# Adding the causal mask in VectorE's score maximum instead of in a TensorE matmul

### Which function is being tuned?

```python
x = x + 0.5 * ffn(layernorm(x), ...)
x = x + attn(layernorm(x), w_q, w_kv, w_dense)
x = x + 0.5 * ffn(layernorm(x), ...)

# attn, SCALE = 128 ** -0.5
q = einsum('bsh,he->bse', x, w_q).reshape(b, sq, 4, 4, 128)
k, v = split(einsum('bsh,he->bse', x, w_kv), 2, axis=-1)      # each (b, sk, 4, 128)
scores = einsum('bqgpd,bkgd->bgqpk', q, k) * SCALE
scores = where(causal, scores, -inf)
probs = softmax(scores, axis=-1)
ctx = einsum('bgqpk,bkgd->bqgpd', probs, v).reshape(b, sq, 2048)
return einsum('bse,eh->bsh', ctx, w_dense)
```

### What does the change do?

The mask matmul is gone, and the third matmul of each score product signals the scores. `causal` is a new fp32 tile of 128 x 512: zeros, and in its last 128 columns -1e30 above the diagonal. VectorE's reduction becomes a `tensor_tensor_reduce`: it adds scores and mask row, scales by -1, writes the masked, negated scores to the SBUF tile `expo`, and accumulates their minimum, the negative maximum, in `s_bias`. ScalarE's exponential then reads `expo`, not PSUM, and writes it in place with scale -1. So a score bank is free again after VectorE's operation (`s_max`), not after the exponential (`e_done`), and the wait for the old contents of `expo` (`normalised`) has moved from ScalarE to VectorE, with a `nop` behind it (`settle`).

```diff
--- before.py
+++ after.py
@@ -32,6 +32,7 @@
 NORM_MIN = 1e-12
 SCALE = float(H) ** -0.5
 MASKED = -1e30
+BIGGEST = 3e38
 
 QKV = 3 * H
 OG = E // 2
@@ -984,6 +985,7 @@
         s_bias = sb("score_neg_max", [P, 2, QT])
         p_sum = sb("prob_sum", [P, 2, QT])
         p_rsum = sb("prob_rsum", [P, 2, QT])
+        causal = sb("causal_row", [P, SEQ])
         expo = sb("exponentials", [P, PROB_COLS])
         prob = sb("probs", [P, PROB_COLS])
         pT = sb("probsT", [P, HL, PT_COLS], F32R)
@@ -996,7 +998,7 @@
         dn = [ps("dense0"), ps("dense1")]
 
         stats_done, mv_done, var_done, rstd_done, z_done = sem("stats"), sem("mv"), sem("var_eps"), sem("rstd"), sem("z")
-        zeroed = sem("zeroed")
+        zeroed, causal_done = sem("zeroed"), sem("causal")
         pj_ready, pj_hi, pj_lo = sem("pj_ready"), sem("pj_hi"), sem("pj_lo")
         s_ready, s_max, e_done, r_done = sem("s_ready"), sem("s_max"), sem("exp"), sem("rsum")
         wide_done, p_done = sem("wide_prob"), sem("prob")
@@ -1079,12 +1081,11 @@
                     pe.wait_ge(pj_lo, use_of(b, ("q", h)) + 1)
                     pe.wait_ge(pj_lo, use_of(b, ("k", h // PER)) + 1)
 
-                reach(pe, e_done, QT * n + turn_of(i) - 1)
+                reach(pe, s_max, QT * n + turn_of(i) - 1)
                 width = max(i + 1, 2) * P
-                product(sc[i % 2][:, 0:width], lambda a: qT[:, h % 2, a, i * P:(i + 1) * P],
-                        lambda c: kT[:, h // PER, c, 0:width], True, False)
-                pe.matmul(sc[i % 2][:, i * P:(i + 1) * P], m.ident_bf[:], m.mask[:], start=False, stop=True,
-                          skip_group_check=True).then_inc(s_ready, 1)
+                mm = product(sc[i % 2][:, 0:width], lambda a: qT[:, h % 2, a, i * P:(i + 1) * P],
+                             lambda c: kT[:, h // PER, c, 0:width], True, True)
+                mm.then_inc(s_ready, 1)
 
             def turn(u, i):
                 _, h, n = u
@@ -1198,8 +1199,15 @@
             def score_max(u, i):
                 _, h, n = u
                 dve.wait_ge(s_ready, QT * n + turn_of(i) + 1)
-                dve.tensor_reduce(s_bias[:, h % 2, i:i + 1], sc[i % 2][:, 0:(i + 1) * P], AX.X, ALU.max,
-                                  negate=True).then_inc(s_max, 1)
+                if isinstance(n, int) and n == 0:
+                    dve.wait_ge(causal_done, 2)
+
+                normalised(dve, n - 1, i)
+                settle(dve)
+                at, width = PROB_AT[i], (i + 1) * P
+                dve.tensor_tensor_reduce(expo[:, at:at + width], sc[i % 2][:, 0:width], causal[:, SEQ - width:],
+                                         -1.0, BIGGEST, ALU.add, ALU.min,
+                                         s_bias[:, h % 2, i:i + 1]).then_inc(s_max, 1)
 
             def prob_rsum(u, i):
                 _, h, n = u
@@ -1299,11 +1307,9 @@
             def exponential(u, i):
                 _, h, n = u
                 act.wait_ge(s_max, QT * n + turn_of(i) + 1)
-
-                normalised(act, n - 1, i)
                 at, width = PROB_AT[i], (i + 1) * P
-                act.activation(expo[:, at:at + width], sc[i % 2][:, 0:width], ACT.Exp, bias=s_bias[:, h % 2, i:i + 1],
-                               accum_out=p_sum[:, h % 2, i:i + 1]).then_inc(e_done, 1)
+                act.activation(expo[:, at:at + width], expo[:, at:at + width], ACT.Exp, bias=s_bias[:, h % 2, i:i + 1],
+                               scale=-1.0, accum_out=p_sum[:, h % 2, i:i + 1]).then_inc(e_done, 1)
 
             def normalise(u, i):
                 _, h, n = u
@@ -1379,6 +1385,10 @@
                     ln_rstd(b + 1, h - 8)
 
 
+            pool.memset(causal[:], 0.0).then_inc(causal_done, 1)
+            pool.wait_ge(causal_done, 1)
+            pool.affine_select(out=causal[:, SEQ - P:], in_=causal[:, SEQ - P:], compare_op=ALU.is_ge, fill=MASKED, base=0,
+                               pattern=[[-1, P]], channel_multiplier=1).then_inc(causal_done, 1)
             for half in range(HL):
                 at = 3 * PT_STEP + 2 * P
                 pool.memset(as_f32(pT[:, half, at:at + P]), 0.0).then_inc(zeroed, 1)
```

### What did one profiled run look like?

The page is one execution under the profiler, slowest core; times in us unless marked ns, Lnnn a source line. Parts: engine busy times, 40 slices in busy tenths (PEclk is TensorE's granted clock), DMA queues, the critical chain, the costliest instruction groups (busy, mean ns, idle before and its releaser), DMA issues. The chain is left out here.

```text
span 3054.6 us, 54540 instructions
## 1 busy us (share of the span) xinstructions
PE 2843.2 (93%) x16740; PEld 2551.8 (84%) x16740; DVE 2212.7 (72%) x5940; ACT 975.2 (32%) x2688; POOL 522.1 (17%) x1426
## 2 busy tenths in 40 slices
PE   4999999999958999999999999999679999999998
PEld 3899999999946888888878787888569999999997
DVE  3788888888865767676767676766458888888887
ACT  2111111111015666565656565656321111111110
POOL 2222322222210000000000000000022322222331
PEclk9999999999979999999999999999779999999999
DMA  3200000000020000000000000000120000000000
GB/s 85 82 1 0 1 1 1 0 1 1 1 69 1 1 1 1 2 1 2 1 2 1 2 1 2 2 1 1 47 64 1 7 7 7 0 7 7 7 0 15
DMA packets 42851, 33.36 MB, mean 11 GB/s; under 512 B 2657, under 2 KB 41569, under 8 KB 42593
## 3 DMA queue, kind: packets, MB, share of 16 engines
q1 hardware_dynamic: 42592, 30.44, 3.3%
HBM read 26.24 MB, written 4.19 MB: 10 GB/s over the span
## 5 line engine op out<-in xcount | busy, mean ns | idle before, releaser
L379 PE MATMUL ffn_ring<-ffn_mix_weights,ffn_yT 128*128 128x384 f32 x6144 | 1271.4, 348 | 77.8 <-DVE ffn_mix_weights L601 66.5
L379 PEld LDWEIGHTS ffn_ring<-ffn_mix_weights,ffn_yT 128*128 128x128 f32 x6144 | 1094.5, 193 | 136.9 <-DVE ffn_mix_weights L601 68.3
L542 DVE SCALAR_TENSOR_TENSOR ffn_mix_sums<-ffn_ring,ffn_w,ffn_mix_sums 128x384 f32<-128x384 f32 x896 | 550.0, 615 | 265.4 <-PE ffn_ring L379 249.6
L430 PE MATMUL ffn_ring<-ffn_out_weights,ffn_avT 128*128 128x512 f32 x1536 | 440.0, 397 | 3.7 <-POOL ffn_avT L807 3.7
L1201 DVE TENSOR_REDUCE attn_score_neg_max<-attn_scores 128x1 f32<-128x512 f32 (+3 forms) x512 | 246.8, 482 | 240.8 <-PE attn_scores L1086 240.2
L1053 PE MATMUL attn_scores<-attn_kT,attn_qT 128*128 128x256 f32 (+2 forms) x1536 | 343.9, 332 | 11.7 <-issue 10.2
L430 PEld LDWEIGHTS ffn_ring<-ffn_out_weights,ffn_avT 128*128 128x128 f32 x1536 | 283.5, 189 | 29.5 <-POOL ffn_avT L807 4.9
L1305 ACT ACTIVATE attn_exponentials<-attn_scores,attn_score_neg_max 128x512 f32<-128x512 f32 (+3 forms) x512 | 269.3, 526 | 106.4 <-DVE attn_score_neg_max L1201 106.4
L557 DVE SCALAR_TENSOR_TENSOR x<-ffn_ring,ffn_w_out,x 128x256 f32 (+1 forms) x512 | 247.5, 483 | 49.7 <-PE ffn_ring L430 18.8
L1053 PE MATMUL attn_ctx<-attn_probsT,attn_v 128*128 128x256 f32 (+2 forms) x1536 | 275.5, 328 | 4.5 <-DVE attn_probsT L1221 4.0
L1221 DVE TENSOR_TENSOR attn_probsT<-attn_turned,attn_probsT 128x512 fp32r<-128x512 f32 (+3 forms) x512 | 247.7, 484 | 36.1 <-ACT attn_probsT L1320 35.7
(11 more groups left out here) (135 smaller groups left out, 3087.2 us busy)
## 6 DMA issues: line engine op xcount, KB each, us to landing
x<-in_L_attn_x_dram SPq DMA_DIRECT2D x8, 512.0 KB, 7.4
ffn_weight_stage<-in_L_ffn_q_proj_dram SPq DMA_DIRECT2D x32, 128.0 KB, 2.1
ffn_weight_stage<-in_L_ffn_k_proj_dram SPq DMA_DIRECT2D x32, 128.0 KB, 2.4
ffn_weight_stage<-in_L_ffn_v_proj_dram SPq DMA_DIRECT2D x32, 128.0 KB, 2.4
ffn_weight_stage<-in_L_ffn_o_proj_dram SPq DMA_DIRECT2D x16, 256.0 KB, 2.6
out_dram<-x SPq DMA_DIRECT2D x8, 512.0 KB, 3.3
attn_weight_stage<-in_L_attn_w_q_dram SPq DMA_DIRECT2D x4, 512.0 KB, 8.2
attn_weight_stage<-in_L_attn_w_dense_dram SPq DMA_DIRECT2D x4, 512.0 KB, 10.1
```

The costliest lines, as they stand in the source:

```text
L379: last = pe.matmul(bank[:, 0:QKV], yT[:, t % 2, h, k * P:(k + 1) * P], wm[:, e, wh, k], start=(n == 0), stop=(n == 3 * CK - 1))
L430: last = pe.matmul(bank[:], avT[:, t % 2, h], wo[:, g, wh], start=(i == 0), stop=(i == 2))
L542: dve.scalar_tensor_tensor(into, bank[:, 0:QKV], w[:, t, e:e + 1], into, ALU.mult, ALU.add).then_inc(mix_done, 1)
```

### What were the times without the change?

| what | before |
|---|---|
| median of 3 executions (lowest to highest) | 3055.77 us (3053.77 to 3057.39) |
| span of the profiled execution | 3054.6 us |
| TensorE matmul / weight load busy | 2843.2 us (93%) / 2551.8 us (84%) |
| VectorE busy | 2212.7 us (72%) |
| ScalarE busy | 975.2 us (32%) |
| GpSimd busy | 522.1 us (17%) |
| mask matmuls | 512 |
| row maxima by VectorE | 512, 246.8 us busy |
| exponentials by ScalarE | 512, 269.3 us busy |

### Did it help?

The edit cost 0.69% of the run time.

| | before | after |
|---|---|---|
| median of 4 executions (lowest to highest) | 3054.77 us (3050.07 to 3057.39) | 3076.48 us (3075.10 to 3077.08) |
| span of the profiled execution | 3054.6 us | 3074.7 us |

The changed kernel is slower: ratio 1.0069, 95% interval 1.0057 to 1.0082. The two mixture stages did not move (the last takes 875.1 us in the trace before and 875.0 us after); the attention, from its first to its last matmul, went from 1261.0 to 1281.1 us.

A forecast was written before the change was run, and what follows sets the result against it. The prediction took TensorE as closest to the limit in attention, but paced by VectorE inside most heads. Its terms, 31 - 6 - 12 - 5 = 8 us less, gave 3048 us, range 3024 to 3078 us.

The forecast's parts named there:

- Mask matmuls: TensorE in attention: 512 mask matmuls removed, four a head at 0.06 us each, 31 us in all.
- the shadow of waits: Score mask matmuls issued ahead of TensorE's waits for VectorE only filled idle time: about 100 x 0.06 = 6 us not gained.
- The new operation is as long as the reduction: VectorE's maximum with two sources and full output costs nothing by width: reduction 692 ns, a subtraction of the same size 681 ns.
- The accumulator's read: VectorE's accumulated result probably needs its own read, guessed at half of ScalarE's 202 ns.
- The delay of the maximum: Read and extra wait on VectorE lengthen TensorE's waits: 12 us before the transposes, some 5 us before the context product.
- The guess of 0.12 us: VectorE's accumulator read with the extra wait, per operation; 100 x 0.12 = 12 us come back before the transposes.
- The sum, 8 us less: Whole kernel: 31 - 6 - 12 - 5 = 8 us less, 3048 us; faster by over 0.2% given 0.45.
- The strongest way to the other side: VectorE's read costs what ScalarE's does, 0.25 us with the wait: 25 and 17 us given back, 3073 us; slower overall 0.35.

### Why was the prediction wrong?

The main cause of the slower time is where TensorE's code lies. Taking out the mask matmuls removed 128 instructions ahead of the attention loop (64 matmuls, each with its weight load), and the loop's start came to lie two instructions ahead of the end of a 16 KB piece of code. At each of the five jumps back, TensorE ran two instructions and then stood 2.8 to 3.4 us until the next piece was there. With 128 instructions put back ahead of the loop and nothing else altered, the changed kernel fell from 3076.48 to 3057.28 us, the time of the kernel before beside it (3057.07 us, ratio 0.9997, 0.9987 to 1.0006). Of the 19.2 us, 15.1 were the gaps at the jumps, and 2.5 the work behind them, part of which ran at the lower clock. The same 128 instructions in the kernel before, which put its loop at the bad place, raised it by 17.4 us to 3074.46 us, with not one operation changed.

Point by point:

- **Mask matmuls: 0.06 us each, some 25 us of gain once those in the shadow of waits are taken off (31 - 6).** The sum is right. With them taken out alone the attention became 9.5 us shorter, although the gaps at the jumps had grown by 15.7 us: worth 25 us. Some of that is luck. The idle time of TensorE's matmuls outside the jumps grew from 76.6 to 91.1 us, 14.5 us and not 6, so a mask matmul freed nearer (25 + 14.5) / 512 = 0.08 us than 0.06 us, an estimate.
- **The new operation is as long as the reduction.** Right: 692 ns both. The accumulator's read, which the prediction guessed at half of ScalarE's 202 ns, takes 83 ns, and in the timeline VectorE's next operation starts together with it (both at 1579.86 us). It ends 8 ns after the operation whose result it reads, so it delays neither VectorE nor ScalarE there.
- **The delay of the maximum gives back 12 us before the transposes and 5 us before the context product.** Right that the maximum is delayed and that TensorE waits longer for it, too small in the sum, and wrong in one place. The changed kernel took 27.8 us more than the kernel with the mask matmuls alone taken out (3074.87 and 3047.07 us, with the same gaps at the jumps): 28 us given back and not 17. TensorE's weight loads waited 20 us more before the transposes (39.0 to 59.2 us) and 4 us more before the projections, a place that the sum did not have, and no more before the context product. With the moved wait and the idle instruction alone added to the kernel before, mask matmuls and plain reduction kept, the time rose by 20.6 us to 3077.77 us, and the wait before the transposes from 31.1 to 47.6 us, 98 times both. The guess of 0.12 us put the price into the read. It lies in the start: in the kernel before the reduction itself carries the wait for the scores, and its start ahead of those transposes comes 36 ns after the last matmul's modelled end; in the changed kernel the wait stands in instructions of their own, and the operation starts after 250 ns.
- **The sum, 8 us less.** Gain and loss cancel instead: with its loop in a good place the changed kernel takes the time of the kernel before. (25 us gained and 28 us given back come from different pairs of runs, and executions of the kernel before alone lie between 3050 and 3060 us.) The late start alone accounts for about 21 of the 28 us given back. Its delay was shorter there (0.17 us, not 0.21 us), and by that proportion it would be 26 us, an estimate. The rest is open: the write of the masked scores and the exponential's longer time (714 ns in place of 682 ns at width 512) were not tried alone.
- **The strongest way to the other side, 3073 us.** It came close to the measured 3076 us for a wrong reason. It priced VectorE's accumulator read with its wait at 0.25 us an operation; the read takes 83 ns, and with the code moved the time is 3057 us while the read is still there.
- **The step that failed** is one the prediction did not have: it counted removed instructions as time on TensorE and not as a shift of the code behind them, a term that measured 17 to 19 us. The mis-sized delay alone would have ended in no change, not in a slower kernel. The 2.1 us gaps at the jumps stood in the waits of the kernel before, as "issue" before the score matmuls, 5 times, and nothing in the sum asked what set them.

The Trainium skill, page "Runtime: NRT & Kernel Launch", section "Instruction fetch mechanics", says that code comes in blocks of 16 KiB (256 instructions), fetched ahead in sequence, and that a taken branch to a block that is not at hand stalls until it has been fetched. This case's traces agree: transfers of 16 KB, about 18 us apart in straight-line parts, and gaps of 1.8 to 2.4 us at each jump with the start well inside a block, 4.6 to 5.6 us with the start two or three instructions ahead of a block's end, where a second block has to come too.

### What carries over to other kernels?

A change in the number of instructions moves every loop behind it: look at the few longest "issue" waits of the limiting engine, and if they stand where a loop jumps back, compare the kernels with the loop in the same place before judging the change. Work taken from an engine that waits for another in each round is given back as longer waits if the other engine's operation starts later: here maxima that started 0.1 to 0.17 us later took back 21 us, where the mask matmuls were worth 25 us. When an operation can't carry its wait itself, price its start, and not only its duration.

### What was not expected of the hardware?

- A jump back to the start of TensorE's loop cost 1.8 to 2.4 us of idle time at one place of the loop and 4.6 to 5.6 us at another, 128 instructions apart. The last code transfer before the loop's first instruction and the one behind it start 3.0 to 3.9 us apart, 0.9 to 1.8 us long each.
- After standing idle at a jump TensorE was granted 1.2 GHz for a stretch at 38 of the 40 jumps of the eight traces. A gap of 4.6 to 4.9 us was followed by more work at that level than one of 1.8 to 2.4 us in the same kernel: 4.1 us more for the same work at five jumps.
- VectorE's read of its accumulator takes 83 ns, ScalarE's 187 to 202 ns.
- VectorE's maximum started 37 ns after the modelled end of the matmul when it carried the wait itself, and 135 to 250 ns after it (by width and operation) when the waits stood in instructions of their own.
- ScalarE's exponential of 512 columns took 714 ns from SBUF in place and 682 ns from PSUM to SBUF.
